# A graph network on one core: the numbers that pick a window are read once for six chunks instead of once a chunk

## The chip, the cores and the metric

The kernel runs on one core of one Trainium2 chip. Inside the core five engines work side by side, each on an instruction list of its own: PE (matrix products), DVE and ACT (elementwise work), POOL (here it issues the indirect DMAs) and SP (here it issues the plain DMAs). They wait for each other through semaphores. The metric is the device time of one execution in microseconds; lower is better.

## The reference

12,500 nodes with 48 features, 400,000 edges sorted by `dst`, and four residual layers on one edge list. Each layer takes a table of node rows, gathers a row for each edge, scales it or not, and sums it into nodes:

```python
edge_index = jnp.stack([src, dst])
h = jnp.maximum(_layernorm(x, axis=-1), 0.0)
x = x + _L0_gnn_ref(h, ...)     # segment_sum(edge_weight * (h @ w)[src], dst)
h = jnp.maximum(_layernorm(x, axis=-1), 0.0)
x = x + _L1_gnn_ref(h, ...)     # gate(edge_attr, types) * h[dst], summed by src
h = jnp.maximum(_layernorm(x, axis=-1), 0.0)
x = x + _L2_gnn_ref(h, ...)     # twice: segment_sum(x[src] * edge_weight, dst)
h = jnp.maximum(_layernorm(x, axis=-1), 0.0)
x = x + _L3_gnn_ref(h, ...)     # three times: segment_sum(w * h[row], col), ChebConv
```

So there are six propagations that gather by `src` and sum by `dst`, and one (the second layer) that gathers by `dst` and sums by `src`.

## The kernel before

The nodes are cut into 98 windows of 128. The edges are sorted into blocks of eight slots (`B`), all from one window to one window, and 128 blocks that share their window make a group. There are 554 groups (`NG`), once in the order of `src` and once in that of `dst`. Two groups are a chunk (`CH = 2`), 277 chunks (`CHUNKS`), and six chunks a turn (`RC = 6`, `RG = 12` groups). Every stage runs over all chunks by `turns_and_rest`: turn 0 written out, a hardware loop (`Fori`) over turns 1 to 45, and a last turn of one chunk. Every engine has such a loop of its own, and the order within an engine is the written order.

Which window a group belongs to is data. The numbers lie in two int32 rows in SBUF, `win_s` and `win_d`, and an engine that needs one reads it into its own registers with `windows(engine, row, at, count)` (L867 to L870); then the register is part of an address (`bass.ds(ws[g] * width, width)`). In the trace the read is one `TENSOR_LOAD` on L868 on the engine's instruction sequencer, shown as `DVEq` or `PEldq`.

The stages that make such reads, in the order of the run:

- **Sending blocks by src** (`shifts`, L929 to L947, once, some 5419 to 6250 us). Per chunk DVE reads two window numbers, compares with `scalar_tensor_tensor` (L934), and writes places `row_s` and `idx` (L944, L946); POOL issues two indirect DMAs (L969).
- **Spreading** (`expand`, six times). PE multiplies one-hots (`onehot`, made by DVE on L1346) with the table rows of the group's window. Three spreadings are weighted: PE L1296, L1305, L1277, then DVE and ACT in alternation (L1355, L1406, L1365, L1411), the first of them 80 columns wide, the other two 48. Three are unweighted: PE L1311, copies by ACT (L1427) and DVE (L1383). POOL writes the result rows out by two indirect DMAs a chunk (L1447).
- **The second layer** (once, 8448 to 9926 us). PE spreads by `dst` (L1815), DVE makes messages (last step L1774), PE adds terms (L1795), and POOL sends them (L1847).
- **Summing** (`collect`, seven times). DVE makes a one-hot of a chunk by a compare of 128 x 1664 (L1520), ACT makes the last three columns of it (L1545, L1552), PE multiplies it with 48 slices of the chunk's messages (L1588) into `sums`, and DVE adds the two groups' sums to the windows they belong to (L1514, in `finish`). `onehot` and `sums` have three buffers (`RS = 3`), the loaded messages `sum_slots` six. DVE's order in a chunk is: compare of chunk c, then the window read and the two additions of chunk c - 1.

Other stages (sorting the edges at the start, layernorms, the tables) make no such reads.

Of the kernel before, what the change touches and what calls it, by code (L numbers as in the profile page):

```python
# [13 lines left out]
CH = 2  # L14
RC = 6
RS = 3
RG = CH * RC
# [58 lines left out]
def gnn_kernel(nc, x, src, dst, edge_attr, edge_weight, node_type, node_vec, w0, b0, w1, b1, w2, b2,  # L76
               emb, adapt, gamma, beta, cheb, cheb_bias, out):
    N, D = x.shape
# [62 lines left out]
    with ctx:  # L141
# [734 lines left out]
        with ExitStack() as s2:  # L876
# [12 lines left out]
            with nc.Block() as block:  # L889
# [36 lines left out]

                @block.vector
                def _(dve):
                    def shifts(i, first, c):  # L929
                        n = i * RC + (c + 1)  # L930
                        ws = windows(DVE_ENGINE, win_d, i * RG + c * CH, CH)
                        dve.wait_ge(ld[c], i * 16 + 16)
                        for g in range(CH):
                            last = dve.scalar_tensor_tensor(  # L934
                                out=junk[:, g, :], in0=iota1_b[:, 0:W], scalar=recc[:, c, g * B, D + SWIN:D + SWIN + 1],
                                in1=delta[:, bass.ds(ws[g] * W, W)], op0=ALU.is_equal, op1=ALU.mult,
                                accum_out=found[:, g:g + 1])
                        last.then_inc(s_found, 1)
                        dve.wait_ge(s_found, n)
                        at = bass.ds(i * RG + c * CH, CH)  # L940

                        dve.wait_ge(s_meta, n)
                        with nc.allow_low_precision(reason="block numbers: whole, below 2^24"):
                            dve.tensor_tensor(row_s[:, c, :], found[:, :], number[:, at],  # L944
                                              ALU.add).then_inc(s_idx, 1)
                            dve.tensor_tensor(idx[:, at], found[:, :], number[:, at], ALU.add).then_inc(s_fnd, 1)  # L946
                        dve.wait_ge(s_fnd, n)  # L947

                    def turn(i, first, many):
                        for c in range(many):  # L950
                            shifts(i, first, c)
                    dve.wait_ge(s_delta, 16)
                    dve.wait_ge(s_num, 2)
                    turns_and_rest(dve, TURNS, REST, turn)
# [245 lines left out]
        def expand(table, width, weighted):  # L1200
# [20 lines left out]
            with ExitStack() as s:  # L1221
# [25 lines left out]
                with nc.Block() as block:  # L1247
# [25 lines left out]
                    def _(pe):  # L1273
# [4 lines left out]
                                      start=False, stop=True, skip_group_check=True).then_inc(x_rest, 1)  # L1278

                        def turn(i, first, many):  # L1280
                            for c in range(many):
                                ws = windows(PE_ENGINE, win_s, i * RG + c * CH, CH)
                                pe.wait_ge(x_oh, i * RC + (bc + c + 1))
                                for n in range(UC):
                                    u = c * UC + n
# [12 lines left out]
                                    for a in range(per):  # L1298
                                        half = n * per + a
                                        g = half // 2  # L1300
                                        for k in range(BH):
                                            of = onehot[:, c % RS, half * BH + k, :]
                                            if weighted:
                                                for j in range(3):
                                                    last = pe.matmul(  # L1305
                                                        rows_at(u, a, k), of,
                                                        flat[:, bass.ds(ws[g] * (3 * width) + j * width, width)],
                                                        start=j == 0, stop=j == 2)
                                            else:
                                                at = k % 2 * (3 * D)  # L1310
                                                last = pe.matmul(got[:, u % NW, k // 2, at:at + 3 * D], of,  # L1311
                                                                 flat[:, bass.ds(ws[g] * (3 * D), 3 * D)],
                                                                 start=True, stop=True)
                                    last.then_inc(x_mm, 1)
                                    if weighted:
# [147 lines left out]
        def collect(of_dram, rel, row, acc, width):  # L1463
# [8 lines left out]
            with ExitStack() as s:  # L1472
# [19 lines left out]
                with nc.Block() as block:  # L1492
# [10 lines left out]

                    @block.vector
                    def _(dve):
                        def finish(i, first, c):
                            ws = windows(DVE_ENGINE, row, i * RG + c * CH, CH)
                            dve.wait_ge(g_mm, i * RC + (bc + c + 1))
                            for g in range(CH):
                                to = acc_flat[:, bass.ds(ws[g] * width, width)]  # L1510
                                if e or c or g or not first:

                                    dve.wait_ge(g_acc, i * (RC * CH) + (ba + c * CH + g))
                                dve.tensor_tensor(to, to, sums[:, c % RS, g, 0:width], ALU.add).then_inc(g_acc, 1)  # L1514

                        def turn(i, first, many):
                            for c in range(many):
                                if c >= RS or not first:
                                    dve.wait_ge(g_mm, i * RC + (bc + c + 1 - RS))
                                dve.tensor_tensor(  # L1520
                                    onehot[:, c % RS, 0:CS - NA, :].rearrange("p n (e b) -> p n e b", b=2),
                                    iota[:, :].rearrange("p (e b) -> p e b", b=2).unsqueeze(1)
                                    .to_broadcast([P, CS - NA, P // 2, 2]),
                                    rel[:, bass.ds(i * RG + c * CH, CH), :, :].rearrange("p g k b -> p (g k) b")
                                    [:, 0:CS - NA, :].unsqueeze(2).to_broadcast([P, CS - NA, P // 2, 2]),
                                    ALU.is_equal).then_inc(g_oh, 1)
                                if c:
                                    finish(i, first, c - 1)
                                elif not first:
                                    finish(i - 1, False, RC - 1)  # L1530
                        dve.wait_ge(g_iota, e + 1)
                        turns_and_rest(dve, TURNS, REST, turn)
                        finish(LAST[0], False, LAST[1])

                    @block.scalar
                    def _(act):
# [116 lines left out]
        with ExitStack() as s4:  # L1653
# [20 lines left out]
            with nc.Block() as block:  # L1674
# [117 lines left out]
                def _(pe):  # L1792
# [9 lines left out]
                        less(i, t, 1, l_second, l_last)  # L1802

                    def turn(i, first, many):
                        for c in range(many):
                            ws = windows(PE_ENGINE, win_d, i * RG + c * CH, CH)
                            pe.wait_ge(l_oh, i * RC + (c + 1))
                            for h in range(2):
                                t = 2 * c + h
# [2 lines left out]
                                for a in range(2):  # L1812
                                    for k in range(BH):
                                        for j in range(3):
                                            last = pe.matmul(  # L1815
                                                ps_hv[:, t % NV, a, k * HV:(k + 1) * HV],
                                                onehot[:, c % RS, (2 * h + a) * BH + k, :],
                                                hv_flat[:, bass.ds(ws[h] * (3 * HV) + j * HV, HV)],
                                                start=j == 0, stop=j == 2)
                                last.then_inc(l_mm, 1)  # L1820
                                for d, step in ((2, less_first), (3, less_second)):
# [180 lines left out]
```

## Time and profile before

| | us |
|---|---|
| median of three runs | 18915.81 (18880.75 to 18934.75) |
| the profiled execution, its own time | 18724.79 |
| its span, first to last instruction | 18723.0 |
| mean granted clock of PE, share of full speed | 0.779 |

The profiled execution ran 1% shorter than the median of the others. All rows below are from it. Times that begin a row count from the start of the span, lengths are in us, means of one instruction in ns. A row of the grouped view reads: line, engine, operation, output, input, count; then busy time and mean of one; then how long the engine was idle just before them, and what released it.

### The profile page before, as it was taken

The page shows a single profiled execution, that of the slowest core. Times are in us where ns is not written, and L with a number is a line of the kernel's source. Part 1 is how long each engine was busy: PE and PEld are TensorE (multiplying, and loading weights), DVE is VectorE, ACT ScalarE, POOL GpSimd, SP SyncE. Part 2 cuts the span into 40 slices and gives each one's busy share as a digit, 9 for nine tenths or more (in the row PEclk, how much of TensorE's full clock was granted, in tenths as well). Part 3 has the DMA queues.
Part 4 walks back from the last instruction along what each step waited for, and adds up shares of the span by engine and source line. Part 5 has one row for each costly group of instructions (what it writes and reads, how often), then busy time and mean ns, then how long its engine had stood idle before and what let it go on. Part 6 is the DMA issues. An engine that isn't in the chain of part 4 may idle for free. (4 is left out here: it accounts for less than half of the span.)

```text
span 18723.0 us, 587874 instructions
## 1 busy us (share of the span) xinstructions
PE 11842.5 (63%) x195694; PEld 9331.3 (50%) x195695; DVE 12140.1 (65%) x25807; ACT 7526.4 (40%) x21291; POOL 7859.4 (42%) x7665
## 2 busy tenths in 40 slices
PE   5666666666630266676776666766676686676668
PEld 4555555555520145564555445654554464465457
DVE  8555555555542266679996766776676676666665
ACT  0111111111112145574446544754563474365355
POOL 0666666666666434303330155035306604613630
PEclk8666777666655599998888889999995596587578
DMA  7333333333345478689998677877678788878876
GB/s 296 105 102 102 103 102 103 101 102 103 103 130 156 81 262 282 229 276 322 336 311 258 231 263 242 274 260 263 227 259 305 272 304 280 303 265 279 306 263 209
DMA packets 1719991, 4103.21 MB, mean 219 GB/s; under 512 B 337506, under 2 KB 626240, under 8 KB 1719094
## 3 DMA queue, kind: packets, MB, share of 16 engines
q1 hardware_dynamic: 1288470, 3065.78, 51.0%
q0 software_dynamic: 431248, 1034.11, 14.7%
q8 instruction: 81, 1.33, 0.0%
q10 hardware_dynamic: 144, 1.60, 0.0%
q14 instruction: 48, 0.39, 0.0%
HBM read 2932.16 MB, written 1702.21 MB: 248 GB/s over the span
## 5 line engine op out<-in xcount | busy, mean ns | idle before, releaser
L1447 POOL DMA_INDIRECT messages<-exp_stage,exp_block_rows x3324 | 3473.3, 1045 | 5968.6 <-DVE exp_stage L1365 2829.2
L845 POOL DMA_INDIRECT records<-rec,row_i x3125 | 3197.2, 1023 | 2197.4 <-DVE rec L746 1340.7
L1588 PEld LDWEIGHTS sum_sums<-sum_slots,sum_onehot 128*128 128x128 bf16 x93072 | 2521.8, 96 | 1138.5 <-issue 1136.3
L1588 PE MATMUL sum_sums<-sum_slots,sum_onehot 128*128 128x48 bf16 (+1 forms) x93072 | 2677.6, 183 | 636.9 <-DVE h L1514 496.8
L1311 PE MATMUL exp_rows<-tab,h 128*128 x13296 | 1764.8, 310 | 1190.8 <-issue 464.6
L1545 ACT ACTIVATE sum_onehot<-iota_b,sum_late_places 128x128 bf16<-128x128 bf16 x5817 | 1910.0, 391 | 768.2 <-PE sum_sums L1588 689.7
L1311 PEld LDWEIGHTS exp_rows<-tab,h 128*128 128x128 bf16 x13296 | 1353.9, 135 | 1601.4 <-issue 1594.2
L1305 PE MATMUL exp_rows<-tab,h 128*128 x39888 | 1686.6, 194 | 179.7 <-issue 176.6
L1305 PEld LDWEIGHTS exp_rows<-tab,h 128*128 128x128 bf16 x39888 | 1547.7, 100 | 471.1 <-issue 269.0
L1427 ACT CAST exp_stage<-exp_rows 128x576 bf16<-128x576 f32 x1662 | 1045.8, 640 | 1709.1 <-PE exp_rows L1311 1342.6
L1365 DVE TENSOR_TENSOR exp_stage<-exp_times,exp_stage 128x384 bf16<-128x384 f32 x1662 | 925.9, 557 | 1094.8 <-ACT exp_stage L1411 920.9
L1383 DVE CAST exp_stage<-exp_rows 128x576 bf16<-128x576 f32 x1380 | 1021.8, 754 | 805.9 <-PE exp_rows L1311 730.4
L1346 DVE TENSOR_SCALAR h<-exp_places,pcol 128x2048 bf16<-128x2048 bf16 x1662 | 1325.6, 798 | 32.0 <-DMA exp_places<-src_places 31.7
L1406 ACT CAST exp_stage<-exp_times 128x384 bf16<-128x384 f32 x1662 | 799.1, 481 | 1192.8 <-DVE exp_times L1355 1031.0
L789 PE MATMUL ps_l<-place_high,turned 98*128 98x98 f16 x3125 | 556.3, 255 | 1117.8 <-issue 963.8
L1296 PE MATMUL exp_rows<-tab,ident_b 128*128 128x512 bf16 x1662 | 671.1, 404 | 881.3 <-DVE exp_times L1355 408.4
L730 DVE TENSOR_TENSOR rank<-ps_l,by_d 128x490 f32<-128x490 f32 x625 | 415.5, 665 | 1232.8 <-remote 1212.6
L1847 POOL DMA_INDIRECT messages<-l_back,l_rows x554 | 546.4, 986 | 1560.4 <-ACT l_back L1722 832.5
L1552 ACT ACTIVATE sum_onehot<-sum_onehot,one_col 128x384 bf16<-128x384 bf16 x1939 | 1161.7, 599 | 0.0
L1514 DVE TENSOR_TENSOR h<-h,sum_sums 128x48 f32 x3324 | 677.2, 204 | 721.9 <-PE sum_sums L1588 469.5
L663 ACT ACTIVATE place_high<-ps_c 98x98 f16<-98x98 f32 x625 | 158.6, 254 | 2317.7 <-remote 2134.5
L686 DVE TENSOR_SCALAR same<-win_row,emeta 128x640 bf16<-128x640 bf16 (+4 forms) x3125 | 1076.7, 345 | 3.1 <-DMA win_row<-src_windows_of_edges 3.1
(301 smaller groups left out, 23067.4 us busy)
## 6 DMA issues: line engine op xcount, KB each, us to landing
sum_slots<-messages SPq DMA_DIRECT2D x1662, 576.0 KB, 5.3
exp_places<-src_places SPq DMA_DIRECT2D x1662, 512.0 KB
sum_slots<-messages SPq DMA_DIRECT2D x277, 600.0 KB, 5.4
messages<-zeros SPq DMA_DIRECT2D x124, 1149.0 KB
l_places<-dst_places SPq DMA_DIRECT2D x277, 512.0 KB
recc<-records SPq DMA_DIRECT2D x277, 448.0 KB
l_gate<-records SPq DMA_DIRECT2D x277, 448.0 KB
records<-fill SPq DMA_DIRECT2D x215, 576.0 KB, 12.9
```

What stands on the lines that cost most here:

```text
L686: return dve.tensor_scalar(same[:, g, j, j * P:K * P], win_row[:, g, j * P:K * P], emeta[:, bass.ds(n * K, K), :][:, j, SWIN:SWIN + 1], No ...
L845: pool.indirect_dma_start(rec_dram, bass.IndirectOffsetOnAxis(ap=row_i[:, g, k:k + 1], axis=0), rec[:, g, k, :], None).then_inc(put[g], 16)
L1305: last = pe.matmul(rows_at(u, a, k), of, flat[:, bass.ds(ws[g] * (3 * width) + j * width, width)], start=j == 0, stop=j == 2)
L1311: last = pe.matmul(got[:, u % NW, k // 2, at:at + 3 * D], of, flat[:, bass.ds(ws[g] * (3 * D), 3 * D)], start=True, stop=True)
L1346: dve.tensor_scalar(onehot[:, c % RS, :, :].rearrange("p n e -> p (n e)"), places[:, c % RP, :], pcol1[:, :], None, ALU.is_equal).then_inc ...
L1365: dve.tensor_tensor(terms(c, n, 2), left(u), terms(c, n, 1), ALU.subtract).then_inc(x_third, 1)
L1383: dve.tensor_copy(*copy_out(dve, i, first, c - 1, n)).then_inc(x_out[1], 1)
L1427: act.copy(*copy_out(act, i, first, c, n)).then_inc(x_out[0], 1)
L1447: pool.indirect_dma_start(lines, bass.IndirectOffsetOnAxis(ap=row_d[:, c, g:g + 1], axis=0), stage[:, c, g, :], None, element_offset=0 if ...
L1545: last = act.activation(late(c)[:, n, :], iota1_b[:, :], ACT.Abs, bias=late_rel[:, c, n:n + 1], scale=-1.0)
L1552: act.activation(late(c), late(c), ACT.Relu, bias=one_col[:, :], scale=-1.0).then_inc(g_late, 1)
L1588: last = pe.matmul(sums[:, c % RS, g, 0:width], onehot[:, c % RS, g * B + k, :], of[:, n * width:(n + 1) * width], start=n == 0, stop=n == ...
```

## The change

Each of the four places reads the numbers of all chunks of a turn at the turn's start, 12 in one instruction, in place of two in each chunk. The last turn, of one chunk, reads two. In the summing, where a chunk's additions come one chunk later, the turn's read takes the last chunk of the turn before with it and leaves the turn's own last chunk to the next (10 numbers in turn 0, 12 in turns 1 to 45, 2 in the rest turn), and the additions that stand behind the loops read their two by themselves. No other work is added or removed.

```diff
-                    def shifts(i, first, c):
+                    def shifts(i, first, c, ws):
                         n = i * RC + (c + 1)
-                        ws = windows(DVE_ENGINE, win_d, i * RG + c * CH, CH)
                         dve.wait_ge(ld[c], i * 16 + 16)
...
                     def turn(i, first, many):
+                        ws = windows(DVE_ENGINE, win_d, i * RG, many * CH)
                         for c in range(many):
-                            shifts(i, first, c)
+                            shifts(i, first, c, ws[c * CH:(c + 1) * CH])
...
                         def turn(i, first, many):
+                            ws = windows(PE_ENGINE, win_s, i * RG, many * CH)
                             for c in range(many):
-                                ws = windows(PE_ENGINE, win_s, i * RG + c * CH, CH)
                                 pe.wait_ge(x_oh, i * RC + (bc + c + 1))
...
-                        def finish(i, first, c):
-                            ws = windows(DVE_ENGINE, row, i * RG + c * CH, CH)
+                        def finish(i, first, c, ws):
                             dve.wait_ge(g_mm, i * RC + (bc + c + 1))
...
                         def turn(i, first, many):
+                            ago = 0 if first else 1
+                            ws = windows(DVE_ENGINE, row, i * RG - ago * CH, (many - 1 + ago) * CH)
                             for c in range(many):
...
                                 if c:
-                                    finish(i, first, c - 1)
+                                    finish(i, first, c - 1, ws[(c - 1 + ago) * CH:(c + ago) * CH])
                                 elif not first:
-                                    finish(i - 1, False, RC - 1)
+                                    finish(i - 1, False, RC - 1, ws[0:CH])
...
-                        finish(LAST[0], False, LAST[1])
+                        finish(LAST[0], False, LAST[1], windows(DVE_ENGINE, row, NG - CH, CH))
...
                     def turn(i, first, many):
+                        ws = windows(PE_ENGINE, win_d, i * RG, many * CH)
                         for c in range(many):
-                            ws = windows(PE_ENGINE, win_d, i * RG + c * CH, CH)
                             pe.wait_ge(l_oh, i * RC + (c + 1))
```

**DVE at the start of a turn's loop body in a summing.** `L70` is the loop's own jump, `ISA` a wait or register operation of the sequencer. Before:

```order
L70 UNCONDITIONAL_BRANCH
L70 ISA
L1520 ISA
L1520 TENSOR_TENSOR sum_onehot<-sum_iota,slots 128x1664
L868 ISA
L868 TENSOR_LOAD win_d
L1508 ISA
L1513 REGISTER_ALU
L1514 ISA
L1514 TENSOR_TENSOR h<-h,sum_sums 128x48
```

Of the change:

```order
L70 UNCONDITIONAL_BRANCH
L70 ISA
L868 TENSOR_LOAD win_d
L1520 ISA
L1521 ISA
L1521 TENSOR_TENSOR sum_onehot<-sum_iota,slots 128x1664
L1507 ISA
L1512 ISA
L1513 ISA
L1513 TENSOR_TENSOR h<-h,sum_sums 128x48
```

The read has moved from behind the turn's first compare to ahead of it, and it is the only one of the body.

**PE at the start of a turn's loop body in an unweighted spreading.** Before:

```order
L70 UNCONDITIONAL_BRANCH
L70 ISA
L868 TENSOR_LOAD win_s
L1283 ISA
L57 REGISTER_ALU
L1311 ISA
L1311 MATMUL exp_rows<-tab,h 128x144 x8
L1311 ISA
L1311 MATMUL exp_rows<-tab,h 128x144 x8
L868 ISA
L868 TENSOR_LOAD win_s
L1283 REGISTER_ALU
```

Of the change:

```order
L70 UNCONDITIONAL_BRANCH
L70 ISA
L868 TENSOR_LOAD win_s
L1283 ISA
L57 REGISTER_ALU
L1311 ISA
L1311 MATMUL exp_rows<-tab,h 128x144 x8
L1311 ISA
L1311 MATMUL exp_rows<-tab,h 128x144 x8
L1283 REGISTER_ALU
L57 REGISTER_ALU
L1311 ISA
```

The turn's first read stands where it stood and now carries 12 numbers; the one ahead of the second chunk, and those of the chunks behind it, are gone.

## Rows read from the trace of the kernel before

**Rows 1.** The page, busy time of each engine over the whole run.

```profile
PE 11842.5 (63%) x195694; PEld 9331.3 (50%) x195695; DVE 12140.1 (65%) x25807; ACT 7526.4 (40%) x21291; POOL 7859.4 (42%) x7665
```

**Rows 2.** Windows: sending, second layer, one summing, one unweighted spreading.

```profile
core 0: us, PE busy (x) PEld busy (x) DVE busy (x) ACT busy (x) POOL busy (x), PEclk, DMA share, GB/s
5419.00:6260.00 841.00, 0.00 (x0) 0.00 (x0) 241.11 (x1662) 191.72 (x1385) 541.34 (x554) 0.50 0.57 155
...
8448.00:9935.00 1487.00, 1071.99 (x14406) 755.94 (x14406) 1356.58 (x3047) 728.26 (x1936) 542.48 (x550) 0.86 0.93 320
...
11764.00:12310.00 546.00, 438.57 (x13573) 367.29 (x13573) 400.51 (x834) 417.27 (x1155) 0.00 (x0) 0.98 0.89 299
14040.00:14985.00 945.00, 597.15 (x4432) 454.71 (x4432) 590.60 (x831) 373.15 (x831) 581.39 (x554) 0.57 0.83 286
```

**Rows 3.** Line L868, whole run: count, ns min/median/max, first and last start.

```profile
L868 DVEq TENSOR_LOAD <-win_d x1939: 4/529/778, 5419.0 to 18569.3; - x194
L868 PEldq TENSOR_LOAD <-win_s x1662: 532/820/2046, 6584.1 to 18015.6; - x185
...
L868 PEldq TENSOR_LOAD <-win_d x277: 532/539/1460, 8448.3 to 9925.3; - x139
L868 DVEq TENSOR_LOAD <-win_s x277: 523/529/550, 10009.2 to 10538.5; - x139
```

**Rows 4.** DVE's sequencer in the summing of 11764 to 12310.

```profile
L868 DVEq FUSED_REGOPS  x270: 53/53/93, 11779.7 to 12293.8; - x135
```

```profile
L1513 DVEq ALU_OP  x540: 40/40/45, 11780.5 to 12295.3; - x180
L1513 DVEq EVENT_SEMAPHORE  x7: 21/21/21, 11764.8 to 12297.7; - x7
```

**Rows 5.** The same summing by groups of instructions.

```profile
L1588 PE MATMUL sum_sums<-sum_slots,sum_onehot 128*128 128x48 bf16 x13296 | 381.9, 183 | 95.8 <-DVE h L1514 88.7 <-DMA sum_slots<-messages 3.8 <-issue 2.4
...
L1520 DVE TENSOR_TENSOR sum_onehot<-sum_iota,slots 128x1664 bf16<-128x1664 bf16 x277 | 283.7, 1024 | 22.9 <-issue 18.5 <-PEq L1481 0.5
...
L1514 DVE TENSOR_TENSOR h<-h,sum_sums 128x48 f32 x554 | 112.9, 204 | 122.5 <-PE sum_sums L1588 82.1 <-DVE h L1514 1.4
```

**Rows 6.** Its waits: total us, times, longest.

```profile
DVE sum_onehot L1520 <- issue: 18.5, 44, 0.4
```

**Rows 7.** Its timeline around the start of a turn: start, us, work.

```profile
12009.09 0.55 DVE L1514 TENSOR_TENSOR h<-h,sum_sums 128x48 f32 x2 [0.52 <-PE sum_sums L1588]
12010.06 1.02 DVE L1520 TENSOR_TENSOR sum_onehot<-sum_iota,slots 128x1664 bf16<-128x1664 bf16 x1 [0.42 <-issue]
```

```profile
12011.63 1.37 PE L1588 MATMUL sum_sums<-sum_slots,sum_onehot 128*128 128x48 bf16 x48 [1.00 <-DVE h L1514]
```

**Rows 8.** Its DMA: KB each, median us to landing.

```profile
sum_slots<-messages SPq DMA_DIRECT2D x277, 576.0 KB, 5.3
```

**Rows 9.** The unweighted spreading of 14060 to 14980, by groups.

```profile
L1311 PE MATMUL exp_rows<-tab,h 128*128 x4348 | 588.0, 313 | 330.7 <-issue 150.8 <-DVE exp_stage L1383 73.3 <-ACT exp_stage L1427 63.7
L1447 POOL DMA_INDIRECT messages<-exp_stage,exp_block_rows x544 | 571.0, 1050 | 349.2 <-ACT exp_stage L1427 178.0 <-issue 139.1 <-DVE exp_stage L1383 15.4
```

**Rows 10.** L868 in the unweighted spreading of 14040 to 14985.

```profile
L868 PEldq TENSOR_LOAD <-win_s x277: 532/848/1672, 14040.6 to 14973.7; - x139
```

**Rows 11.** The weighted spreading of 10650 to 11750, by groups.

```profile
L1355 DVE TENSOR_TENSOR exp_times<-exp_rows,slots 128x384 f32<-128x384 f32 x554 | 309.0, 558 | 3.9 <-PE exp_rows L1305 2.1 <-remote 1.5
L1365 DVE TENSOR_TENSOR exp_stage<-exp_times,exp_stage 128x384 bf16<-128x384 f32 x554 | 308.6, 557 | 329.2 <-ACT exp_stage L1411 244.9 <-issue 84.3
```

**Rows 12.** The first, wide weighted spreading, 6584 to 7830.

```profile
L1355 DVE TENSOR_TENSOR exp_times<-exp_rows,slots 128x384 f32<-128x384 f32 x554 | 307.7, 555 | 4.2 <-PE exp_rows L1305 3.9
```

**Rows 13.** The second layer's waits.

```profile
PE ps_hv L1815 <- DVE l_whole L1774: 300.9, 358, 2.4
```

**Rows 14.** The sending by src, 5419 to 6260, by groups.

```profile
L969 POOL DMA_INDIRECT laces_weights_and_blocks<-sent,row_s x554 | 541.3, 977 | 308.9 <-issue 142.7 <-DVE row_s L944 141.7 <-ACT drel L917 23.3
L934 DVE SCALAR_TENSOR_TENSOR junk<-iota_b,recc,delta 128x98 f32<-128x98 bf16 x554 | 161.2, 321 | 426.7 <-issue 331.1 <-DVE idx L946 57.7 <-DMA recc<-records 37.8
```

More of the change, by code:

```diff
@@ L1306, in turn @@
                                                         rows_at(u, a, k), of,
-                                                        flat[:, bass.ds(ws[g] * (3 * width) + j * width, width)],
+                                                        flat[:, bass.ds(ws[c * CH + g] * (3 * width) + j * width, width)],
                                                         start=j == 0, stop=j == 2)
@@ L1311, in turn @@
                                                 last = pe.matmul(got[:, u % NW, k // 2, at:at + 3 * D], of,
-                                                                 flat[:, bass.ds(ws[g] * (3 * D), 3 * D)],
+                                                                 flat[:, bass.ds(ws[c * CH + g] * (3 * D), 3 * D)],
                                                                  start=True, stop=True)
@@ L1817, in turn @@
                                                 onehot[:, c % RS, (2 * h + a) * BH + k, :],
-                                                hv_flat[:, bass.ds(ws[h] * (3 * HV) + j * HV, HV)],
+                                                hv_flat[:, bass.ds(ws[c * CH + h] * (3 * HV) + j * HV, HV)],
                                                 start=j == 0, stop=j == 2)
```

## Prediction
> **What bounds the kernel now.** I read the engines' shares first: no engine is over 65% busy over the whole run [rows 1], so the stages have different limits, and each must be read alone. Next the windows of the touched stages [rows 2]: the second layer is bound by DVE (1356.58 of 1487 us busy), sending by src has POOL at 541.34 of 841, and a summing has PE, DVE and ACT all between 367 and 439 of 546, none of them full. So a summing is bound by turns of waiting. The third view is line L868, the reads themselves [rows 3]: 1939 + 277 of them on DVE at 529 ns, 1662 + 277 on PE at 820 and 539 ns. A read holds up its engine's list for that time, but costs only where nothing runs beside it.
>
> **What one read of 12 numbers costs.** Everything hangs on this, and the trace shows reads of two numbers only: 529 ns, minimum 522 [rows 3]. The lower end is that the number doesn't matter: 0.53 us. The upper end is that each pair costs as much again: 6 x 0.529 = 3.17 us. Between them I split the 529 ns. What a sequencer's small operation takes is 53, 40 and 21 ns [rows 4]; their sum of 114 ns is my estimate of the fixed part, which leaves (529 - 114) / 2 = 207 ns a number. Then 12 numbers take 0.115 + 12 x 0.207 = **2.6 us**, and 10 take 2.2. I choose this, since 529 ns is ten times a plain register operation and reads look like round trips one behind the other; but no row excludes a round trip shared by all numbers. The Trainium skill ("Runtime: NRT & Kernel Launch", section "Instruction fetch mechanics") says that such a load costs about 200 ns a register even in bulk; the 529 ns for two agree with it, and an estimate of 12 x 0.2 = 2.4 us by that page would make the sum below about 90 us smaller. That page speaks of loads from HBM; this row lies in SBUF.
>
> **Summings, seven.** Before, each chunk's read stands behind its compare on DVE. The compare takes 1.02 us and the read 0.53 [rows 3, 5], so the read is over while DVE's arithmetic is still at the compare, and what the additions behind it wait for is PE, 0.52 us at 12009.09 [rows 7], 82.1 us in all [rows 5], not the sequencer. **Removing the six reads is worth nothing.** The new read stands ahead of the turn's first compare. There DVE is idle already: 44 times 0.42 us with no releaser ("issue"), the loop's jump and setup [rows 6, 7]. And PE is waiting for that compare: 1.00 us before it starts at 12011.63 [rows 7]. It waits for DVE for 88.7 us of the stage, DVE for PE for 82.1, and PE for the loaded messages just 3.8 [rows 5]. The two engines hand over to each other, with no stock between them at a turn's start, so the read adds its whole length to each turn. The messages do not absorb it: they land 5.3 us after issue [rows 8], and six buffers last six chunks of 546 / 277 = 1.97 us. So per summing 45 x 2.6 + 2.2 (turn 0) + 0.53 (rest turn) = 119.7 us; that behind the loops was there before. Times seven: **+838 us**. At the lower end (0.53) it is 7 x 47 x 0.53 = +174, at the upper 7 x (45 x 3.17 + 2.65 + 0.53) = +1021. Each 0.1 us of the read is worth 7 x 45 x 0.1 = 32 us.
>
> **Unweighted spreadings, three.** PE is idle there 330.7 us, 150.8 of it with no releaser [rows 9]: its sequencer is behind, and a read at the head of each chunk (848 ns median here [rows 10]) is part of that. With five of six reads gone at most 5/6 x 150.8 = 126 us come back in a stage. Not all: PE also waits for the copies of DVE and ACT (73.3 and 63.7 us), and POOL needs 2 x 1.05 = 2.1 us of the 3.4 us of a chunk and waits 139.1 us for its own issue [rows 9]. I take two thirds, 86 us. The turn's read grows from 0.85 to 2.6 us, on the same engine that has nothing queued at a turn's start: 46 x 1.75 = 80 us. Net -6 a stage, **-18 us**. With reads at 0.85 us or less the term is -258 to -300 (bound: -378 at the whole 126).
>
> **Weighted spreadings.** In the two narrow ones DVE and ACT alternate: L1355 and L1365 take 1.115 us a unit of DVE, L1365 waits 244.9 us for ACT, and L1355 waits for PE only 2.1 us in 554 times [rows 11]. PE is ahead of them, and its reads are hidden by that lead. Nothing comes back and nothing is lost: 0, and 2 x 46 x 1 = 92 us if the longer read eats through the lead. In the wide one it is 3.9 us [rows 12], but PE has just two buffers to be ahead by, so I put 10 us there (0 to 46 x 1.8 = 83).
>
> **Second layer.** DVE is the bound, and PE waits 300.9 us in 358 times for it, 0.84 us each [rows 13]; five reads of six were hidden by that. The turn's read grows by 2.06 us, of which 0.84 or more is covered: at most 1.2 x 46 = 56, I take **+30 us**.
>
> **Sending by src.** DVE reads ahead of its L934, and POOL waits 141.7 us for `row_s`, which comes out of it [rows 14]. That is the most that can come back; POOL's own issue holds for 541.3 + 142.7 us of 841 [rows 14]. The turn's long read gives most of it back (46 x 2.07 = 95 us of 277 x 0.53 = 147 removed). I take **-30 us** (0 to -142).
>
> **The sum.** 838 - 18 + 10 + 30 - 30 = +830 us. The profiled execution would go from 18,725 to 19,555 us. The median of the runs shown, 18,916, lies 1% above the profiled one, and the terms are fixed durations, so I add the same to it: 18,916 + 830 = about **19,750 us**, 4.4% slower.
>
> **Rivals.**
>
> A, the forecast: a read costs by its numbers, 2.1 to 3.17 us for 12. With the unweighted term at 138 us for each us of the read, the sum at 2.1 us is 7 x 45 x 2.1 + 17 (the other reads) - 86 - 30 + 25 = about +590, and at 3.17 us 1021 + 62 - 30 + 65 = about +1120. So 19,500 to 20,035 us. Chance 0.50.
>
> B, in between: part of the numbers' time overlaps, 0.9 to 2.1 us. The summings' loss still outweighs the rest: 18,930 to 19,500 us. Chance 0.18.
>
> C, the other side: the read costs nearly the same for 12 numbers as for two. For it speaks that it is one instruction, and that the same read of two varies from 522 to 2046 ns [rows 3], so most of it may be the way there. Then the summings lose 174 (at 0.53), the unweighted spreadings give 300, sending by src 30: -156, so 18,760 us. The point from which this decides is the read's length: at 0.87 us the sum is 7 x 45 x 0.87 + 4 - 255 - 30 = about 0. So 18,760 to 18,930 us (down to 18,640 with every gain at its bound). The Trainium skill ("DMA: Bandwidth & Descriptors", section "Latency and other measured facts") names a floor of about 600 ns for such a load, and unrolling to amortize it, which would be this case; the 522 ns here lie below that floor. Chance 0.32, of which just over half is a clear gain.
>
> D, the summings' stall is made up for by an engine that works ahead in the meantime (ACT's columns, the loads): then 12 numbers cost little there. PE's 1.00 us of waiting [rows 7] speaks against it; PE has nothing it could do. It would give 18,900 to 19,100 us, and its chance lies within B's.
>
> **How the numbers follow.** 0.3% of 18,916 is 57 us, about what a measurement of this kernel tells from no change. Below 18,859 lies a bit over half of C: 0.15. Within 18,859 to 18,973 the rest of C and the edge of B: 0.14. Above: 0.71. The range runs from 18,850 (leaving out some 0.13 at the bottom) to 19,950 (leaving out the top of A, 0.06). A's own range is 19,500 to 20,035.
>
> **What would show it.** L868 in the profile after: 46 + 1 reads a stage, those of 12 numbers near 2.6 us (C: under 0.9). In a summing the idle time ahead of the compare, put down to "issue", grows from 0.42 to 3.0 us, 45 times, and the stage from 546 to 665 us; PE's wait for DVE grows as much. The narrow weighted spreadings stay at 1100 us within 10. An unweighted one stays within 30 us of 945, with fewer and longer idle times of L1311. Sending by src gets up to 30 us shorter. I am wrong if a read of 12 numbers takes under 0.9 us, or if the summings' compare starts on time in spite of it.

## The result, and the profile after

The changed kernel took 20,037.85 us (median of four, 20,011.67 to 20,065.92), the kernel before 18,898.28 in the same comparison: **1.0609 times as long (95% interval 1.0592 to 1.0625), 1140 us slower**. I had forecast 19,750 us, +830, and a range up to 19,950. The sign and the place were right; the size was short by 310 us, and two terms behind it were wrong in kind.

The page's part 1 after the change, against [rows 1]: the engines do the same work, in a longer span (some 1,800 matmul records are missing from this trace; the weight loads, PEld, are all there).

```profile
PE 11998.9 (60%) x193890; PEld 9804.8 (49%) x195695; DVE 12037.8 (60%) x25807; ACT 7547.0 (38%) x21291; POOL 7804.3 (39%) x7665
```

The windows of the stages shown in [rows 2], with the change: sending by src, second layer, the third summing, the first unweighted spreading. Columns as there.

```profile
5533.00:6374.00 841.00, 0.00 (x0) 0.00 (x0) 242.55 (x1662) 197.03 (x1385) 539.12 (x553) 0.50 0.55 155
...
8747.00:10234.00 1487.00, 1067.06 (x14408) 748.16 (x14408) 1357.85 (x3047) 728.32 (x1939) 543.13 (x551) 0.87 0.93 320
...
12240.00:12950.00 710.00, 472.63 (x13434) 429.78 (x13573) 394.80 (x835) 418.07 (x1155) 0.00 (x0) 0.83 0.72 230
14844.00:15810.00 966.00, 576.94 (x4432) 428.37 (x4432) 579.58 (x832) 373.88 (x831) 579.53 (x554) 0.63 0.82 280
```

Nearly the whole loss is in the summings: this one is 164 us longer (546 to 710), and PE's granted clock in it has fallen from 0.98 to 0.83. From first to last compare the seven together go from 3695 to 4876 us, +1181. The sending and the second layer, each from POOL's first indirect DMA to its last, have not moved by more than 6 us. The span of the profiled execution grew by more, 1341 us; 113 of them lie ahead of the first changed stage (it begins at 5532.5 against 5419.0), in sorting that the change leaves alone. So stages are compared by their lengths, not by where they stand. The read itself, L868, in that summing, in the sending, and in the unweighted spreading (against [rows 3] and [rows 10]):

```profile
L868 DVEq TENSOR_LOAD <-win_d x48: 526/2732/2768, 12240.8 to 12939.8; - x48
```

```profile
L868 DVEq TENSOR_LOAD <-win_d x47: 13/848/1120, 5532.5 to 6371.0; - x47
```

```profile
L868 PEldq TENSOR_LOAD <-win_s x47: 551/1234/2272, 14844.6 to 15796.9; - x47
```

The same instruction with 12 numbers takes 2.73 us in a summing and 0.85 us in the sending, both on DVE. None of my rivals had this: A held in one stage and C in the other. The waits of the summing, against [rows 6]:

```profile
PE sum_sums L1589 <- DVE h L1513: 203.9, 122, 4.1
DVE sum_onehot L1521 <- issue: 146.3, 47, 3.3
```

DVE's idle time ahead of the turn's compare went from 44 times 0.42 us to 47 times 3.1, as forecast (3.0). The timeline of one turn's start, DVE and then PE, to set beside [rows 7]:

```profile
12513.53 0.54 DVE L1513 TENSOR_TENSOR h<-h,sum_sums 128x48 f32 x2
12517.27 1.02 DVE L1521 TENSOR_TENSOR sum_onehot<-sum_iota,slots 128x1664 bf16<-128x1664 bf16 x1 [3.20 <-issue]
```

```profile
12514.09 1.37 PE L1589 MATMUL sum_sums<-sum_slots,sum_onehot 128*128 128x48 bf16 x48 [0.59 <-DVE h L1513]
12518.89 2.08 PE L1589 MATMUL sum_sums<-sum_slots,sum_onehot 128*128 128x48 bf16 x48 [3.43 <-DVE h L1513]
```

The same 48 matmuls take 1.37 us before the stall and 2.08 behind it. The windows of 2 us over the turn before show why; the eighth column is the granted clock:

```profile
12504.00:12506.00 2.00, 1.88 (x49) 1.77 (x50) 1.06 (x2) 0.05 (x1) 0.00 (x0) 0.66 0.17 66
12506.00:12508.00 2.00, 2.00 (x47) 1.86 (x46) 1.43 (x3) 1.45 (x4) 0.00 (x0) 0.50 0.38 37
12508.00:12510.00 2.00, 1.82 (x56) 1.52 (x54) 1.39 (x4) 1.73 (x5) 0.00 (x0) 0.99 0.84 278
...
12514.00:12516.00 2.00, 1.37 (x48) 1.33 (x49) 0.07 (x1) 1.31 (x5) 0.00 (x0) 1.00 0.87 286
12516.00:12518.00 2.00, 0.00 (x0) 0.00 (x0) 0.73 (x1) 0.99 (x3) 0.00 (x0) 1.00 0.98 363
12518.00:12520.00 2.00, 1.11 (x29) 1.14 (x30) 1.64 (x4) 0.00 (x0) 0.00 (x0) 0.57 0.61 229
```

The clock falls to half speed (0.50, that is 1.2 GHz) between 2.0 us before PE starts again and 0.5 us behind that, here shortly before 12518.89. It stays there for 3.4 us in these windows, and returns to full speed (2.4 GHz) until the next stall. The trace has one such fall in each of the 315 turns (45 in each of seven summings), 176 of them 3.4 us long and 139 of them 6.8; the kernel before has 4 in the same turns. The matmuls of the whole stage take 193 ns in the mean, against 183 in [rows 5]:

```profile
L1589 PE MATMUL sum_sums<-sum_slots,sum_onehot 128*128 128x48 bf16 x13296 | 443.0, 193 | 233.1 <-DVE h L1513 203.9 <-issue 14.9 <-DMA sum_slots<-messages 9.4
```

### The profile page after: what moved, and what is told of

It is laid out like the page before. It is cut to its first block and busy times, and to the rows that moved or that the text cites. A ratio compares the mean times of both kernels' runs of the same rounds, so it can differ in the third digit from the quotient of the medians.

```text
span 20064.1 us, 580157 instructions
## 1 busy us (share of the span) xinstructions
PE 11998.9 (60%) x193890; PEld 9804.8 (49%) x195695; DVE 12037.8 (60%) x25807; ACT 7547.0 (38%) x21291; POOL 7804.3 (39%) x7665
## 5 line engine op out<-in xcount | busy, mean ns | idle before, releaser
L1589 PE MATMUL sum_sums<-sum_slots,sum_onehot 128*128 128x48 bf16 (+1 forms) x93072 | 3102.2, 193 | 1632.6 <-DVE h L1513 1223.5
L845 POOL DMA_INDIRECT records<-rec,row_i x3125 | 3148.8, 1008 | 2359.2 <-DVE rec L746 1502.0
L1589 PEld LDWEIGHTS sum_sums<-sum_slots,sum_onehot 128*128 128x128 bf16 x93072 | 2960.6, 103 | 1896.8 <-issue 1886.7
L1311 PE MATMUL exp_rows<-tab,h 128*128 x13296 | 1747.3, 305 | 1237.6 <-issue 482.0
L1311 PEld LDWEIGHTS exp_rows<-tab,h 128*128 128x128 bf16 x13296 | 1291.1, 131 | 1693.5 <-issue 1652.6
L1305 PE MATMUL exp_rows<-tab,h 128*128 x39888 | 1658.3, 195 | 572.3 <-ACT exp_stage L1403 267.4
L1305 PEld LDWEIGHTS exp_rows<-tab,h 128*128 128x128 bf16 x39888 | 1548.7, 101 | 331.0 <-issue 143.3
L784 PE MATMUL ps_l<-by_d,same 128*128 128x98 bf16 x9375 | 849.8, 248 | 523.0 <-issue 519.9
L1521 DVE TENSOR_TENSOR sum_onehot<-sum_iota,slots 128x1664 bf16<-128x1664 bf16 x831 | 851.3, 1025 | 453.8 <-issue 444.2
```

Of the source, the lines that this page charges most:

```text
L845: pool.indirect_dma_start(rec_dram, bass.IndirectOffsetOnAxis(ap=row_i[:, g, k:k + 1], axis=0), rec[:, g, k, :], None).then_inc(put[g], 16)
L1305: last = pe.matmul(rows_at(u, a, k), of, flat[:, bass.ds(ws[c * CH + g] * (3 * width) + j * width, width)], start=j == 0, stop=j == 2)
L1521: dve.tensor_tensor(onehot[:, c % RS, 0:CS - NA, :].rearrange("p n (e b) -> p n e b", b=2), iota[:, :].rearrange("p (e b) -> p e b", b=2). ...
L1589: last = pe.matmul(sums[:, c % RS, g, 0:width], onehot[:, c % RS, g * B + k, :], of[:, n * width:(n + 1) * width], start=n == 0, stop=n == ...
```

## Experiments

Each was compared with the kernel before on its own chip. There the kernel before took 18,668 to 18,674 us, so differences to it count, not the bare times. Kernels that undo the summings' part are built on the change.

### Which part loses

Only the summings changed:

> The kernel before with only the seven summings changed. In the profile of the change each summing is 162 to 179 us longer, 1190 us together, and all other touched stages together 40 us. If the summings are the whole loss: +1150 to +1200 us, about 20,070. If the other three edits cost something between them that the profiled runs hide: under +1100 us, below 20,000. The read of 12 numbers stays at 2.73 us here.

Measured: 19,857.07 against 18,668.06 us, ratio 1.062 (1.0596 to 1.0644): +1189 us.

All but the summings (`finish` reads its two numbers again, as before):

> The change with the summings as before. By the summings theory: within 50 us of the kernel before, on either side (the profiles show each unweighted spreading 7 to 19 us longer, the sending 8 us longer, the rest equal). By my prediction's terms with a read of 0.85 us: -258 for the unweighted spreadings and -30 for the sending, so about 18,610. It tells whether removing five reads of six gives anything back anywhere.

Measured: 18,642.59 against 18,668.06 us, ratio 0.9986 (0.9972 to 0.9999): 25 us less, at the edge of what can be told. So the summings are the whole loss, and five reads of six taken out of the other stages give next to nothing. The two sum to +1164, 1.0624, near the 1.0609 of the change (which would be +1137 here). The change itself was not run on this chip; below, +1164 stands for it.

### Why 2.73 us here and 0.85 there

In the summing the turn's read begins two numbers early, at `i*12 - 2`; elsewhere at `i*12`. Either the start matters, or the place.

```diff
-    ws = windows(DVE_ENGINE, row, i * RG - ago * CH, (many - 1 + ago) * CH)
+    if ago and many == RC:
+        ws = windows(DVE_ENGINE, row, i * RG - 4, 16)[2:]
+    else:
+        ws = windows(DVE_ENGINE, row, i * RG - ago * CH, (many - 1 + ago) * CH)
```

> The change, with the summings' turn read started at i*12-4 and 16 numbers long in place of i*12-2 and 12 long, so that it starts on a multiple of 16 bytes. Theory 'start': four numbers come at a time when the read starts on 16 bytes (0.85 us for 12), one at a time when not (2.73 us); then this read of 16 takes 1.1 us, the clock falls less, and the kernel comes to about +350 us (7 x 45 x 1.1), 19,250. Theory 'place': a read is slow in a summing because of what runs there; then 16 numbers take 3.6 us and the kernel is slower than the change, 20,300 or more.

Measured: 19,173.83 against 18,668.06 us, ratio 1.0251 (1.0225 to 1.0276), +506 us. L868 in its third summing:

```profile
L868 DVEq TENSOR_LOAD <-win_d x48: 543/1100/1122, 11929.2 to 12529.7; - x48
```

Four numbers more, and 1.10 us in place of 2.73. The place is out, the start is it. The loss, however, fell less than expected: +506, not +350.

A first attempt to measure reads by themselves showed nothing:

> The kernel before with 18 reads, four times over, added on DVE ahead of the sending by src, when DVE has nothing else; their results are unused. Each has a line of its own: 1, 2, 3, 4, 6, 8, 10, 12 and 16 numbers from number 0; then from number 1 four; from 2: two, four, eight and 12; from 3, 4, 6 and 8: 12. Theory 'start' (16 bytes): 0.09 + 0.25 us for each four and 0.22 for each single: 4 numbers 0.34, 8 numbers 0.6, 12 numbers 0.85 from 0, 4 and 8, but 2.73 from 2, 3 and 6; 4 from 1 or 2 take 0.97. Theory 'place': 12 numbers take 0.85 us from anywhere. My prediction's split: 0.115 + 0.207 a number everywhere.

Measured: 18,655.06 against 18,667.51 us. The trace holds 4155 reads on L868, as before, and none on the added lines: reads whose numbers nothing uses are not executed. The second attempt used each number:

```diff
+    def use_all(ws, n):
+        for r in ws:
+            dve.tensor_copy(junk[:, 0, 0:1], delta[:, bass.ds(r, 1)]).then_inc(s_probe, 1)
+            n += 1
+            dve.wait_ge(s_probe, n)
+        return n
```

> As the run e4_reads_measured, whose trace showed none of the added reads since nothing used their numbers: now each number read is used as an address by a small DVE copy, and the 18 reads stand there three times. Expected lengths by theory 'start': from 0: 1 number 0.31, 2 numbers 0.53, 4 numbers 0.34, 8 numbers 0.60, 10 numbers 1.09, 12 numbers 0.85, 16 numbers 1.10 us; 12 numbers 0.85 from 4 and 8, 2.73 from 2, 3 and 6; 4 numbers from 1 or 2, 0.97. By my prediction's split 0.115 + 0.207 a number from anywhere: 12 numbers 2.6, 4 numbers 0.94.

Measured, one execution, 18,857.13 us with the probes. The source view of 11 of the 18 added lines: 1, 3, 4, 10, 12 and 16 numbers from number 0; 8 and 12 from number 2; then 12 from 3, 4 and 8. The middle number is the median in ns.

```profile
L963 DVEq TENSOR_LOAD <-win_d x3: 320/321/546, 5417.2 to 5541.0; - x3
L967 DVEq TENSOR_LOAD <-win_d x3: 744/744/744, 5419.2 to 5542.8; - x3
L969 DVEq TENSOR_LOAD <-win_d x3: 348/353/353, 5420.9 to 5544.4; - x3
L975 DVEq TENSOR_LOAD <-win_d x3: 1069/1070/1072, 5428.3 to 5551.4; - x3
L977 DVEq TENSOR_LOAD <-win_d x3: 848/849/856, 5432.2 to 5555.5; - x3
L979 DVEq TENSOR_LOAD <-win_d x3: 1095/1096/1096, 5436.5 to 5559.8; - x3
L987 DVEq TENSOR_LOAD <-win_d x3: 1843/1843/1844, 5447.9 to 5570.9; - x3
L989 DVEq TENSOR_LOAD <-win_d x3: 2725/2725/2725, 5452.1 to 5575.0; - x3
L991 DVEq TENSOR_LOAD <-win_d x3: 2723/2725/2726, 5458.2 to 5581.5; - x3
L993 DVEq TENSOR_LOAD <-win_d x3: 854/855/855, 5464.4 to 5587.7; - x3
L997 DVEq TENSOR_LOAD <-win_d x3: 855/855/856, 5474.9 to 5598.2; - x3
```

The rows follow one rule within 0.04 us: about 0.1 us, and then 0.25 us for each four numbers if the read starts at a multiple of four (16 bytes), the rest at 0.22 us each; 0.22 us for each number if it does not. Four numbers from 0 (353 ns) are cheaper than three (744). (2725 - 1843) / 4 = 220 ns is the single number, (1096 - 849) = 247 ns the four. This is the rule of a read on DVE with little beside it; the 2.73 us in a busy summing fit it too. On PE it was tried in place, with reads of 14 from `i*12 - 2` in the wide spreading and the second layer:

> The change, with PE's turn reads of the wide spreading and of the second layer started two numbers early and 14 long. Theory 'start': they take 0.09 + 14 x 0.22 = 3.2 us instead of 0.85. Then the stages show what a long read costs where an engine is ahead: by the predicted terms scaled to it at most 46 x (3.2 - 0.85) = 108 us a stage, expected 20 in the wide spreading and 60 in the second layer. Theory 'place': they take about 1 us and nothing moves.

Measured: 20,095.05 against 18,667.51 us, ratio 1.0763 (1.0745 to 1.0781), +1428: 264 us more than the +1164 above. The reads of the wide spreading and of the second layer, and the windows of the two stages in the same order (with the change the first window was 1246 us long, with a clock of 0.99):

```profile
L868 PEldq TENSOR_LOAD <-win_s x47: 556/4306/5460, 6574.4 to 7968.0; - x47
...
L868 PEldq TENSOR_LOAD <-win_d x47: 556/4723/5573, 8772.1 to 10366.5; - x47
```

```profile
6574.00:7980.00 1406.00, 894.61 (x14408) 695.95 (x14408) 800.92 (x1385) 654.71 (x1939) 538.13 (x552) 0.90 0.64 232
8772.00:10380.00 1608.00, 1068.09 (x14408) 782.76 (x14408) 1359.70 (x3047) 742.77 (x1939) 544.57 (x552) 0.82 0.86 296
```

The start decides on PE too (12 from `i*12` took 0.85 us at the median in the second layer of the change), but there the long reads took 4.3 and 4.7 us and not 3.2, and the stages lost about 160 and 120 us where I had expected 20 and 60. The clock fell in both, to 0.90 and 0.82, so the stages lost by that as well. Why PE's reads are longer than DVE's rule is open: neither a lone read on PE nor other work beside one was tried, and DVE's reads in the busy summings were not longer.

### Why a turn loses 3.8 us for a read of 2.7

In e1 a turn lost 1189 / (7 x 45) = 3.77 us. PE was given matmuls to do in the stall, ahead of its wait for the one-hots, into the buffer that nobody reads:

```diff
+    for _ in range(14 if c == 0 and not first and many == RC else 1):
         pe.matmul(unread[:, :], ident_b[:, :], places_flat[:, 0:512], start=True, stop=True)
     pe.wait_ge(g_oh, i * RC + (bc + c + 1))
```

> The change, with 13 more of the matmuls whose result nobody reads at each turn's start in a summing, while PE waits for the late compare. Each turn loses 3.7 us, the read is 2.73. Theory 'clock': the missing 1 us is PE at half its granted clock after the stall (matmuls 40 ns apart instead of 25); PE kept busy keeps the clock at 0.98, and a summing comes down from 698 to about 660 us, the kernel by 250 us to 19,790. Theory 'refill': the 1 us is the ring of one-hots filling up again; then the granted clock may rise but the stage stays near 695 us, or gets longer by the added matmuls.

Measured: 19,564.37 against 18,668.06 us, ratio 1.046 (1.0435 to 1.0486), +896: 268 us less than the +1164, with 13 more matmuls a turn. The window of its third summing, and in its grouped view the matmuls that the change had at 193 ns:

```profile
12026.00:12690.00 664.00, 555.45 (x14158) 420.85 (x14158) 384.27 (x832) 415.78 (x1155) 0.00 (x0) 0.99 0.76 246
```

```profile
L1590 PE MATMUL sum_sums<-sum_slots,sum_onehot 128*128 128x48 bf16 x13296 | 381.3, 183 | 103.8 <-DVE h L1513 99.1 <-DMA sum_slots<-messages 4.4 <-issue 0.3
```

The clock is back at 0.99, the stage at 664 us, and the matmuls at the 183 ns of [rows 5], while the read still takes 2.74 us. The clock falls only twice in its 315 turns. So "clock" holds and "refill" falls: of the 3.77 us, 268 / 315 = 0.85 came from PE's clock.

The shortest stall, two numbers read ahead of the compare:

```diff
+    if not c and not first:
+        early = windows(DVE_ENGINE, row, i * RG - CH, CH)
     if c >= RS or not first:
         dve.wait_ge(g_mm, i * RC + (bc + c + 1 - RS))
```

> The run e2_all_but_summings with one thing more: in the summings the two numbers of the turn's first additions are read ahead of the first compare in place of behind it (0.53 us, 45 times, seven summings); the other chunks' reads stay behind their compares. By place: each turn loses the read's 0.53 us and what the clock adds. Without the clock 7 x 45 x 0.53 = 167 us more than e2; with as much on top as in e3 (1.8 us lost at a read of 1.1) about 270 us.

Measured: 18,878.12 against 18,670.15 us, ratio 1.0116 (1.0097 to 1.0135), +208, or +233 beside e2. The loss of a turn, each as (difference to before + 25) / 315 but e1's, which is 1189 / 315. Beside it stand the mean length of a turn in the trace, from first compare to first compare; the clock in the window of the third summing; and how often the clock fell in the 315 turns:

| | read, us | lost a turn, us | length of a turn, us | granted clock | falls |
|---|---|---|---|---|---|
| e2, none ahead | 0 | 0 | 11.41 | 0.98 | 4 |
| e9, 2 numbers | 0.53 | 0.74 | 12.14 | 0.94 | 55 |
| e3, 16 from a multiple of 4 | 1.10 | 1.69 | 13.01 | 0.92 | 206 |
| e5, 12, PE kept busy | 2.74 | 2.92 | 14.18 | 0.99 | 2 |
| e1, 12 | 2.73 | 3.77 | 15.09 | 0.83 | 315 |

Each loss is the read and some more, and the more grows with the falls of the clock. In e5, where it does not fall, a turn is 2.77 us longer than e2's: the read's 2.74 and nothing besides. The clock's share is shown by e5 alone; for e9 and e3 it is inferred from the last two columns.

### The reads behind the compares

```diff
     if c:
+        if c == 1:
+            ws = windows(DVE_ENGINE, row, i * RG, 12)
+        finish(i, first, c - 1, ws[(c - 1) * CH:c * CH])
     elif not first:
+        finish(i - 1, False, RC - 1, windows(DVE_ENGINE, row, i * RG - CH, CH))
```

> The change, but in the summings two numbers (of the last chunk of the turn before) are read behind the turn's first compare and 12, from i*12, behind its second: 0.53 and 0.85 us, both shorter than a compare (1.02 us). If the place of the read is what costs, the loss is gone and this equals the run e2_all_but_summings, within 30 us (0.9986 of before). If fewer reads save time on DVE's list, it is faster than e2 by up to 7 x 45 x 4 x 0.1 = 126 us.

Measured: 18,639.64 against 18,670.15 us, ratio 0.9987 (0.9979 to 0.9996), as e2. It reads less often than the kernel before and loses nothing; nor does it gain more than e2. With e2 it is the best version found, some 0.13% better than before.

### Why fewer reads gave nothing in the unweighted spreadings

> The run e2_all_but_summings, but PE in the three unweighted spreadings reads no window numbers at all: it takes fixed windows, so those spreadings send other rows than the reference's. It shows the most that reads can be worth there. If reads are hidden by PE's lead, the three stages stay within 10 us of 935 each; by my prediction's step (reads behind the idle time put down to issue) they fall to about 810 to 850 us, 250 to 370 us together.

Measured: 18,610.16 against 18,670.15 us, ratio 0.9966 (0.995 to 0.9982): 60 us less than before, 35 less than e2. The two ratios' intervals overlap, but the traces agree: the three stages, each from POOL's first indirect DMA to its last, are 36 us shorter together than in e2. No read at all is worth that little. PE's waits in the first of the three, in e2 and then in e10:

```profile
ACT exp_stage L1427 <- PE exp_rows L1311: 441.6, 356, 3.7
...
PE exp_rows L1311 <- issue: 169.0, 197, 3.2
...
PE exp_rows L1311 <- DVE exp_stage L1383: 111.2, 124, 2.9
```

```profile
ACT exp_stage L1430 <- PE exp_rows L1314: 487.9, 386, 4.4
...
PE exp_rows L1314 <- DVE exp_stage L1386: 121.8, 151, 2.4
PE exp_rows L1314 <- issue: 105.1, 131, 3.0
```

64 us of "issue" went with the last reads, but only 12 or so of them reached the stage. Two more, built on e2, looked for what does hold it:

> The run e2_all_but_summings, but in the unweighted spreadings each of POOL's two indirect DMAs a chunk sends the first half of every row only (1152 of 2304 bytes; same number of DMAs and rows), so the summings add partly old messages. It asks what holds those stages at 3.4 us a chunk, since leaving out all of PE's reads (e10) gave only 9 to 14 us each. If the DMA engines' time holds them (share 0.82 in the profile): each stage falls by 100 us or more, the kernel by 300 or more. If the alternation of PE, ACT and DVE holds them: under 30 us a stage.

Measured: 18,678.96 against 18,674.34 us, ratio 0.9988 (0.9974 to 1.0003). The median and the ratio of paired rounds differ by 0.14%, within its interval, and the ratio is e2's: no gain that can be told (in the traces each stage is some 6 us shorter than e2's). The DMA share in the stage fell from 0.82 to 0.65:

```profile
14045.00:14975.00 930.00, 576.74 (x4364) 418.98 (x4364) 578.64 (x820) 368.32 (x820) 574.82 (x550) 0.60 0.65 219
```

> The run e2_all_but_summings with one more matmul, whose result is overwritten, at the head of each unit of the unweighted spreadings, as the weighted ones have (L1296). PE's granted clock is 0.63 there. If that clock holds the stage, the added work lifts it above 0.8 and the real matmuls, 301 ns now, shorten; the stage falls by 50 us or more each, and this is faster than both kernels. If it does not hold it: same, or each stage longer by up to 1108 x 0.38 us minus PE's idle time, at most 60 us each.

Measured: 18,720.8 against 18,674.34 us, ratio 1.0027 (1.0014 to 1.004). The window of the stage, and in its grouped view the real and the added matmuls:

```profile
14055.00:15000.00 945.00, 653.43 (x5384) 437.69 (x5381) 574.91 (x810) 363.94 (x817) 564.57 (x541) 0.90 0.81 277
```

```profile
L1314 PE MATMUL exp_rows<-tab,h 128*128 x4306 | 489.3, 241 | 0.0
L1299 PE MATMUL exp_rows<-tab,ident_b 128*128 128x512 bf16 x1076 | 448.1, 416 | 273.5 <-DVE exp_stage L1386 112.3 <-issue 106.7 <-ACT exp_stage L1430 39.4
```

The clock rose to 0.90, the real matmuls went from 301 to 241 ns, and the stage grew by some 25 us. That does not clear the clock: the added matmuls took 448 us of PE in this window and the real ones gave back about 4306 x 0.06 = 258, so PE was busy for longer (653 us against 557 in e2). It shows only that the clock, bought this way, does not pay. So neither the bytes sent nor the reads hold the stage. What does stays open; PE's clock without added work, the number of POOL's DMAs and the copies of ACT and DVE were not tried.

## Why the prediction was wrong

- **Where the summings' reads stand: right.** The reads behind the compares were worth nothing (e8 reads less often than e2 and is no faster), the one ahead of the compare falls on the path (e9: two numbers there cost 208 us, or 233 beside e2). PE had nothing to do meanwhile, so rival D was rightly put low.
- **"What one read of 12 numbers costs": right in one place, wrong in the others.** The split of 529 ns into 0.115 and 0.207 a number gave 2.6 us; the summings had 2.73. But it took every read as the same. I had the start `i*12 - 2` in the diff and did not ask whether it matters; a read starting at a multiple of four costs 0.85 us for 12. So the longer reads put into the spreadings, the second layer and the sending were wrong: those took 0.85 to 1.32 us at the median. The rule of about 200 ns a register in the Trainium skill ("Runtime: NRT & Kernel Launch", section "Instruction fetch mechanics") fits e7's singles (220 ns), and not its fours (62 ns a number).
- **"The read adds its whole length to each turn": the step that failed.** It added 3.77 us for a read of 2.73. The term was 838 us, the measurement 1189. Of the 351 missing, 268 are PE's clock after the stall (e5), which I had not priced at all, and 45 x 7 x 0.13 = 41 are the longer read; about 40 are open. By the lengths of a turn the clock's part is (15.09 - 14.18) x 315 = 287 us, which leaves about 20 open. The path and the wait were right; the cost of PE's work behind the wait was taken as unchanged.
- **Unweighted spreadings, -18 us: near the truth by luck, two errors that cancel.** I expected about 258 us back and 240 lost on longer reads. By POOL's DMAs the three took 11 us less than before in e2's trace and 31 more in the change's own. The reads turned out short (1.23 us median), and even all reads gone give back about 35 us more (e10). The step "two thirds of 5/6 of issue" took an idle time's label for its worth (and two thirds of 126 is 84, not 86).
- **Weighted spreadings 0, second layer +30, sending -30, wide spreading +10:** in e2's trace each of these stages is within 5 us of before, again by POOL's DMAs. Their reads are covered at their true length. e6 has longer ones: in the wide spreading, where L1355 waited for PE only 3.9 us [rows 12], reads longer by 46 x 3.4 = 156 us cost about 160; in the second layer 46 x 3.9 = 178 cost 120. The fallen clock is in both costs.
- **Range:** its top, 19,950, cut off the top of A (20,035). That the measured 20,038 lies at A's very end is luck: A had 3.17 us a read there and no clock term. With the read's 2.73 us the predicted summings come to about 880 us, and the rest is mostly the clock.

## What to carry to other kernels

A register read costs by where it stands and where it starts. In these summings it was free behind an instruction that ran longer than it, however often it came; ahead of the one that everybody waits for, it cost its length. Batch such reads from a multiple of four numbers, and in multiples of four. When a change makes PE wait longer in each turn, look at its granted clock before and after and price the matmuls behind the stall at the slower rate. An idle time put down to "issue" need not come back when the work thought to be behind it goes: leave the suspected work out once, and see.

## What the runs showed of the hardware

- A register read from SBUF on DVE (e7): 321 ns for one number, 353 for four from a multiple of four, 744 for three, 849 against 2725 ns for 12 depending on the start alone.
- PE's reads were longer than DVE's rule in some stages: 14 numbers from two short of a multiple of four, 3.2 us by the rule, took 4.7 at the median in the second layer (e6), and 12 from a multiple of four, 0.85 by the rule, took 1.23 in the first unweighted spreading (the change). Why is open.
- PE's granted clock fell to 0.50 once in each turn of the summings, for 3.4 or 6.8 us, about when PE started again after the stall (3.43 us idle in the turn shown). It also fell in 206 of 315 turns of e3 and in 55 of e9. 13 matmuls whose result nobody reads, put into the stall, kept the clock at 0.99, and the kernel was 268 us shorter than the sum of e1 and e2.
